# First router rows reloaded by token tile, and the first logits ahead of the second transposes, in a gated mixture-of-experts layer

### What does this kernel compute?

```python
x = x + tanh(g_xattn) * xattn(layernorm(x), token_ids, ctx)   # four experts chosen by token id
h = layernorm(x).reshape(2048, 512)
logits = h @ gate_weight.T                                   # 2048 x 64, float32
scores = softmax(logits)
w, idx = top_k(masked_to_best_3_of_8_groups(scores), 6)
slot = idx * 192 + min(rank_of_token_within_expert, 191)      # place in the expert's buffer
buf = zeros(64 * 192, 512).at[slot].set(h[token])
y = expert_ffn(buf)[slot] weighted by w, plus shared_ffn(h)
out = x + tanh(g_ffn) * y
```

### What does the change do?

The first four tiles are loaded as four loads of one token tile each, whole rows of 512 values (2 KB), with a semaphore for each tile; the bytes are the same. The sixteen first transposes go tile by tile in place of column piece by column piece, and a bank is reported when its fourth tile is in. On TensorE `logit(0)` now stands ahead of `turnB(1)`, and `turnB(2)` ahead of `logit(1)`.

```diff
-            for k in range(KH):
-                sp.dma_start(rows[:, 0:4, k * P:(k + 1) * P], x1_tiled[:, 0:4, H + k * P:H + (k + 1) * P]).then_inc(s_h0[k], 16)
+            for n in range(4):
+                sp.dma_start(rows[:, n, 0:H], x1_tiled[:, n, H:2 * H]).then_inc(s_h0[n], 16)
...
+            def turnB_first():
+                for n in range(4):
+                    pe.wait_ge(s_h0[n], 16)
+                    for k in range(KH):
+                        last = nc.tensor.transpose(PS[:, k, n * P:(n + 1) * P], rows[:, n, k * P:(k + 1) * P], ident[:, :])
+                        if n == 3:
+                            last.then_inc(s_tB, 1)
...
-            turnB(0)
-            for c in range(4):
-                if c < 3:
-                    turnB(c + 1)
-                else:
-                    turn_group(0, 0)
-                logit(c)
-                if c > 0:
-                    turn_logits(c - 1)
+            turnB_first()
+            logit(0)
+            turnB(1)
+            turnB(2)
+            logit(1)
+            turn_logits(0)
+            turnB(3)
+            logit(2)
+            turn_logits(1)
+            turn_group(0, 0)
+            logit(3)
+            turn_logits(2)
             turn_logits(3)
```

More of the change, by code:

```diff
@@ L275, in build @@
         s_shhi, s_shlo = sem("shared_hi_ready"), sem("shared_lo_ready")
-        s_h0 = [sem(f"h_first_loaded{k}") for k in range(KH)]
+        s_h0 = [sem(f"h_tile_loaded{n}") for n in range(4)]
         s_hl = [None] + [sem(f"h_loaded{i}") for i in range(1, 4)]
@@ L1391, in _ @@
             pe.wait_ge(s_ac, NT)
+            def turnB_first():
[5 more added lines that the diff above has]
+                            last.then_inc(s_tB, 1)
             def turnB(c):
-                if c > 0:
-                    pe.wait_ge(s_hl[c], 16)
+                pe.wait_ge(s_hl[c], 16)
                 for k in range(KH):
[L1397 to L1400, removed]
+                    pe.wait_ge(s_hTf, KH * (c - 1) + k + 1)
                     for n in range(4):
```

### What does the profiler show before the change?

How to read it: one execution, slowest core, us unless ns; L and a number is a source line. 1 busy time by engine, 2 the same in 40 slices (tenths; PEclk the granted TensorE clock), 3 DMA queues, 4 the chain that set the end, 5 groups by cost and what they waited for, 6 DMA issues and landing times.

```text
span 1183.6 us, 25353 instructions
## 1 busy us (share of the span) xinstructions
PE 1125.7 (95%) x7109; PEld 988.3 (84%) x7110; DVE 870.8 (74%) x1943; ACT 739.1 (62%) x1507; POOL 499.6 (42%) x457
## 2 busy tenths in 40 slices
PE   4999979999999799999999999999999999999992
PEld 4788866899999788898888889888888988888881
DVE  7687753875333488888888888888888888888861
ACT  3222243223222388888888888888888888888861
POOL 4445310007777444443444434343444435344423
PEclk9999989999999899999999999999999999999996
DMA  4453251114444388888888888888888888888838
GB/s 175 139 196 125 97 194 42 55 54 135 134 145 127 91 266 255 251 269 242 270 255 266 256 251 265 246 270 256 263 258 260 259 249 273 248 271 257 261 50 142
DMA packets 70558, 240.14 MB, mean 203 GB/s; under 512 B 13407, under 2 KB 15583, under 8 KB 61630
## 3 DMA queue, kind: packets, MB, share of 16 engines
q1 hardware_dynamic: 38494, 169.73, 42.8%
q0 software_dynamic: 32032, 70.01, 23.8%
HBM read 193.39 MB, written 48.46 MB: 204 GB/s over the span
## 4 chain that ended last, share of the span: by engine, by line
PE 80%; POOL 9%; issue 4%; DVE 3%; DMA 2%; ACT 1%; POOLq 0%; SPq 0%; DVEq 0%; ACTq 0%
PE PS L1562 25%; PE PS L1579 23%; PE PS L1564 12%; POOL slot_token L534 7%; PE PS L1304 4%; PE PS L1306 4%; PE PS L1305 4%; PE PS L1505 4%; PE PS L1452 2%; PE PS L1410 1%; PE PS L1334 1%; PE PS L1361 1%; DMA rows<-x_rows 1%; PE PS L1402 1%; POOL out L579 1%
## 5 line engine op out<-in xcount | busy, mean ns | idle before, releaser
L1562 PE MATMUL PS<-xT,parts 128*128 128x384 f32 (+1 forms) x1536 | 434.4, 354 | 1.8 <-DVE xT L1215 1.8
L1564 PE MATMUL PS<-xT,parts 128*128 128x192 f32 (+1 forms) x1536 | 387.0, 252 | 0.0
L561 POOL DMA_INDIRECT out<-ot,tokc x128 | 186.2, 1454 | 383.4 <-ACT ot L746 349.7
L1210 DVE TENSOR_TENSOR parts<-raw,parts 128x704 fp32r<-128x704 f32 (+2 forms) x448 | 337.1, 798 | 1.7
L685 ACT ACTIVATE parts<-raw 128x704 fp32r<-128x704 f32 (+2 forms) x448 | 299.8, 711 | 0.0
L1562 PEld LDWEIGHTS PS<-xT,parts 128*128 128x128 f32 (+1 forms) x1536 | 275.6, 179 | 12.9 <-issue 2.0
L1564 PEld LDWEIGHTS PS<-xT,parts 128*128 128x128 f32 (+1 forms) x1536 | 279.5, 182 | 2.8
L1579 PE MATMUL PS<-parts,actC 128*96 128x512 f32 (+1 forms) x1152 | 281.3, 397 | 0.0
L1579 PEld LDWEIGHTS PS<-parts,actC 128*96 128x96 f32 (+1 forms) x1152 | 181.3, 162 | 72.4 <-DVE actC L1252 0.5
L546 POOL DMA_INDIRECT xg<-token_rows,gtok x128 | 136.9, 1070 | 51.6 <-issue 38.4
L534 POOL DMA_INDIRECT slot_token<-tok_id,slot_of x96 | 95.9, 999 | 136.7 <-DVE slot_of L1122 107.7
(11 more groups left out here) (213 smaller groups left out, 1479.6 us busy)
## 6 DMA issues: line engine op xcount, KB each, us to landing
raw<-wgu SPq DMA_DIRECT2D x64, 1408.0 KB
raw<-wdA SPq DMA_DIRECT2D x64, 512.0 KB, 6.5
raw<-wdB SPq DMA_DIRECT2D x64, 192.0 KB, 7.6
xrow<-x_rows SPq DMA_DIRECT2D x8, 1024.0 KB, 6.5
token_rows<-rows SPq DMA_DIRECT2D x4, 1152.0 KB
raw<-ctxT SPq DMA_DIRECT2D x4, 1024.0 KB, 9.9
out<-xrow SPq DMA_DIRECT2D x8, 512.0 KB, 2.9
out<-fb POOLq DMA_DIRECT2D x8, 512.0 KB, 12.6
```

The source lines that it names most:

```text
L561: pool.indirect_dma_start(out, bass.IndirectOffsetOnAxis(ap=tokc[:, par, c:c + 1], axis=0), ot[:, par, c, :], None, bounds_check=T - 1, oo ...
L1210: v.tensor_tensor(w_part(par, 1, lo, n, r), raw[0:r, par * WE + lo:par * WE + lo + n], w_part(par, 0, lo, n, r).bitcast(F32), ALU.subtract ...
L1562: mm(PS[0:r, b0 + u, 0:2 * CAP], w_part(par, 0, lo, r), xT[:, par, k, :, :].rearrange("p t n -> p (t n)"), start=(k == 0), stop=False)
L1564: last = mm(PS[0:r, b0 + u, 0:CAP], w_part(par, 1, lo, r), xT[:, par, k, 0, :], start=False, stop=(k == KH - 1))
```

### How long did it take before?

| what | value |
|---|---|
| median of 3 runs | 1185.44 us (1185.02 to 1185.91) |
| the profiled execution, its own time | 1185.32 us |
| its span in the profile | 1183.6 us |
| TensorE busy | 1125.7 us (95%) |
| GpSimd's share of the chain that ended last | 9%, of it the slot scatter L534 7% |
| granted TensorE clock, 162 to 168 us | 0.96 |
| granted TensorE clock, 168 to 192 us | 0.80 |
| granted TensorE clock, 192 to 275 us | 1.00 |
| DMA rate, 162 to 168 us / 168 to 192 us | 222 / 208 GB/s |
| logits' matmuls L1410 | 32, 15.4 us busy |
| router's transposes L1402 | 64, 11.0 us busy |

### What happened to the run time?

The kernel needs nearly the same time, 0.28% less.

The changed kernel takes 1181.93 us (median of ten runs, 1179.46 to 1183.33) against 1184.99 us of the kernel before (ten runs, 1183.94 to 1186.20): 3.06 us less, a ratio of 0.9972 with a 95% interval of 0.9963 to 0.9981.

The account below looks back on a forecast made before the run. The prediction took the second block's load, then TensorE alone, to bound the place. Its terms -4.34 - 1.78 + 1.8 + 0.3 = -4.0 us gave 1181.4 us, range 1179.6 to 1183.5.

Parts of the forecast that it names:

- What bounds the place: Waits run through the reload, then TensorE alone, idle until the second block lands at 172.54; time won reaches the end nearly whole.
- The first logits out from behind the load: On TensorE, the first block's logits run in the gap before the second block's landing, taking out their 4.34 us.
- the second transposes at a full clock: On TensorE, the second block's transposes find the clock up and cost 1.90 us in place of 3.68: -1.78 us.
- The third transposes wait for the copies: The third block's transposes, now right behind the second's, wait a little for ScalarE's copies: +0.3 us.
- The first logits end 1.8 us after the second block would have landed: Begun at the low clock after the first copy, the eight logit matmuls take about 5 us, ending near 174.3: +1.8 us.
- The first block no later: Row-wise loads fetch the same bytes in longer pieces, so the first block is expected no later; first copy at about 169.5.
- The strongest way to the other side: Clock stays low through first logits (7.2 us, ending near 177); gain lost and about 1 us more, 1186.4 us; no chance given.

### Why was the prediction right, and which term was mis-sized?

The prediction was 1181.4 us, 4.0 us less than before; measured were 1181.93 and 3.06 us less. The main cause is the one that it named: the first block's logits no longer wait in TensorE's order behind the second block's load. With that order alone, and the column loads of before, the kernel takes 1179.26 us against 1184.92 (ratio 0.9955, 0.9943 to 0.9968). With the token tile loads alone it takes 1184.52 (ratio 1.0002, 0.9992 to 1.0012).

The parts are measured in one stretch, from the landing of the last scatter to the start of the last copy of the transposed logits, in one profiled execution of each kernel. Point by point:

- **What bounds the place.** It was said that the chain waits for the second block, then runs through TensorE alone, and that time won there comes through to the end. The stretch went from 34.78 to 31.68 us, and from there to the end of the slot scatter's L534 it stayed 195.78 and 195.70 us. That held.
- **The first logits out from behind the load (-4.34 us), and the second transposes at a full clock (-1.78).** Both held: the second and third transposes together take 3.65 us, where the second alone took 3.68 at the low clock.
- **The third transposes wait for the copies (+0.3).** No such wait showed: 3.65 us for 32 against twice 1.90, so -0.15.
- **The first logits end 1.8 us after the second block would have landed.** This is the term that was mis-sized. In the changed kernel they end 13.56 us after the scatter landed, and the second block's transposes began 10.39 us after it before: 3.17 us, not 1.8. The matmuls themselves were cheaper than forecast (4.68 us for about 5); the first copy ended 8.84 us after the scatter, where 7.35 had been reckoned (169.5 us less 162.15). The forecast's own figures, 169.5 and about 5, also give an end at 174.5 and not at the 174.3 that it used. With the measured terms the sum is -4.34 - 1.78 - 0.15 + 3.17 = -3.10 us, which is the stretch's change. That the total came so near is in part luck: 1.37 us too little in this term is offset by 0.45 too much in the one above.
- **"The first block no later".** The forecast counted on the longer pieces for this, and they did not deliver it. With column pieces and the new order the fourth piece was being transposed 6.6 us after the scatter landed, with tiles the fourth tile 7.4 us after. Of this difference 0.56 us is a later issue: SyncE took 1.19 us to issue one of the tiles, so that the fourth went out 2.11 us after the scatter, for 1.55. One execution each, and in another with column pieces, where matmuls whose result nobody uses filled TensorE's waits, it was 8.2 us, so this part of the delay is not shown to come from the shape. What does come from the shape is the order of the work: a column piece completes a bank, so ScalarE copies three banks while loads are still landing, and the logits start 7.22 us after the scatter; with tiles all four copies follow the last tile, and the logits start at 8.89.
- **The strongest way to the other side, a clock that stays low through the first logits.** It did not come: the matmuls' spacing fell from 0.85 to 0.43 us within them, 2.4 us after they began. The forecast priced this way at about 1 us more than before, but the terms that it named add up to more: first logits that end at 177 (-4.34 + 4.46), nothing won in the second transposes, 1.78 lost in the third and 0.76 in second logits at 4.34 for 3.58, about 2.7 us.

So the change holds one half that wins and one that gives part of it back. The order alone gained 5.11 us of stretch, order and tile loads together 3.10. With the order alone only 0.40 us of the logits' 4.34 come back, as the second transposes start 10.79 us after the scatter for 10.39; with the whole change 3.17 come back. In run times the two kernels are 2.7 us apart, but they were timed beside different runs of the kernel before and the intervals of their ratios overlap (0.9943 to 0.9968 and 0.9963 to 0.9981), so that the loss is well seen in one trace of each kernel and less surely in the medians. Of its 2.01 us, 1.67 are the later start of the logits (8.89 less 7.22) and 1.04 their partly low clock (4.61 us from their start to the next group's, less 3.57). From this come off 0.70 us, because with the order alone the second and third transposes take 4.34 us to the start of the next logits, for 3.64, as the third block's load has not landed yet.

The longer pieces did not make the loads clearly faster: from issue to landing the four took a median of 3.8 us as column pieces of 512 B and 3.9 us as tiles of 2 KB under the new order, and 4.7 and 4.2 us under the old one. The Trainium skill, "DMA: Bandwidth & Descriptors", Specifications, gives 512 B as the smallest transfer for line rate. The traces agree with that as far as they go.

The clock is the second cost in this place. With 23 float32 products whose result nobody uses put into TensorE's waits as fillers, and nothing else changed, the kernel before takes 1182.41 us against 1185.55 (ratio 0.9977, 0.9968 to 0.9987), as large a gain in run times as the change's; the second transposes take 1.75 us for 3.68 and the first logits 3.58 for 4.34. Its profiled stretch is only 1.56 us shorter, because there the second transposes start 1.15 us later, behind a late fourth piece and the fillers. With 16 fillers in the changed kernel it takes 1181.16 us against 1185.55 (0.9957, 0.9941 to 0.9974), and its stretch is 2.38 us shorter than that of the kernel before with fillers, or 1.23 without that late start; the run times differ by 1.25 us, with overlapping intervals. The two costs are thus separate: filling the wait with other matmuls saves the clock, filling it with the first logits saves the logits' time too, and the clock in part with tiles. Much of what the whole change gains can so be had through the clock alone; the 5.11 us of the order alone cannot, as the two groups at the full clock save 2.69 us.

Microsecond by microsecond, the granted clock is 0.50 from 168 to 177 us before, and 0.50 from 169 to 172 us with the change; with the order alone it is 1.00 throughout. Before, it had thus fallen ahead of the wait of 2.52 us for the second block, which runs from 170.02 to 172.54 us: that wait did not lower it. The Trainium skill, "TensorE: Matmul & The Clock Gate", section "Loop structure matters more than you think", sets matmuls that stay back to back against a loop with a long wait for a DMA between them, which runs at the lower clock. The traces agree in direction: the lower clock came while TensorE waited time and again for the first block's loads, and with fillers in these waits the granted clock was 1.00 from 168 to 192 us, for 0.80 before and 0.93 with the change. The order alone shows that such waits need not lower it.

Three things stay open: which waits lower the clock or keep it low; whether order alone keeps the full clock in every execution (one profile shows it, with two pieces landing together); and how order alone with fillers would run, which was not tried.

### What carries over to other kernels?

Where an engine works in order, look for work whose data is already there standing behind a wait for later data, and move it ahead of that wait; the profile shows it as a DMA on the chain with ready work right behind it. When a load is cut into pieces, cut it so that each piece completes something that the next engine can take; a cut by which everything completes with the last piece gives up the overlap, even where its transfers are longer. Before crediting a reordering, fill the wait with dummy work once, and no further than the landing: it tells what part of the gain was the clock.

### What did the runs show of the hardware that was not expected?

- The same transposes and logits ran at a granted clock of 0.80 (before), 0.93 (the whole change) or 1.00 (order alone) from 168 to 192 us. Order alone had waits of 0.98, 0.56 and 0.79 us on TensorE just ahead and kept 1.00. Tiles with the new order had four waits of 0.60 to 1.20 us and one of 0.42 us for the copy, and about the first three of the eight matmuls of the logits ran at the lower level. Tiles with the old order had waits of 0.91 and 0.81 us, and the granted clock was down at 0.50 from 167 us on. So waits of about the same size stood ahead of a fall in two kernels and not in the third; what made the difference is not shown.
- Issuing one of the four first loads took SyncE 0.33 to 0.51 us in most cases. In all four profiles with tiles one of the four took 0.94 to 2.42 us, and in two of the four profiles with column pieces one took 1.12 and 1.45 us.
- A float32 matmul of the identity on 128 columns shows as two matmuls of 0.11 us; 45 such products, reckoned as one matmul each, outlasted the waits that they were to fill, and the kernel took 1187.44 us for 1184.92, where 23 brought it to 1182.41 for 1185.55.
